# GpSimd's product with C taken for pairs of slots, after VectorE's SBUF operations

## What was changed

GpSimd's product takes two neighbouring slots in one instruction of 128x1024, with C broadcast over the two; the carry copy takes two columns at once. Before the pair's product GpSimd waits for the odd slot's scan and for those VectorE operations that are placed at that odd slot: products with B, half sums for delta, normalisations. VectorE's list has these three kinds first behind the scan. The signals `hc_ready` and `carry_saved` count pairs. `B_DVE` and `B_ACT` name the same split of the products with B as `TD` did.

```diff
-TD = 1
+B_DVE = [(t, 3) for t in range(4)]
+B_ACT = [(t, n) for t in range(4) for n in range(4) if (t, n) not in B_DVE]
...
-        def one_group(b, s):
+        def two_groups(b, s):
...
-            h = hs[:, s % HRING, :]
+            h = hs[:, s % HRING:s % HRING + 2, :]
...
-            pool.wait_ge(h_ready.sem, h_ready.at(b, s + 1))
+            pool.wait_ge(h_ready.sem, h_ready.at(b, s + 2))
...
-                nc.gpsimd.tensor_copy(carry[:, at:at + 1], h[:, last:last + 1]).then_inc(carry_saved.sem, 1)
-                pool.wait_ge(carry_saved.sem, carry_saved.at(b, at + 1))
+                nc.gpsimd.tensor_copy(carry[:, at:at + 2], h[:, :, last]).then_inc(carry_saved.sem, 1)
+                pool.wait_ge(carry_saved.sem, carry_saved.at(b, at // 2 + 1))
...
-            nc.gpsimd.tensor_tensor(h, h, Crep[:, r, :], ALU.mult).then_inc(hc_ready.sem, 1)
+            nc.gpsimd.tensor_tensor(h, h, Crep[:, r:r + 1, :].to_broadcast([P, 2, CH]), ALU.mult) \
+                .then_inc(hc_ready.sem, 1)
...
-            if 0 <= s < SLOTS:
-                one_group(b, s)
+            if 0 <= s < SLOTS and s % 2 == 1:
+                pool.wait_ge(h_ready.sem, h_ready.at(b, s + 1))
+                for r in range(ROUNDS):
+                    for i in range(2):
+                        if at := unit(RSLOTS * r - 9 + 2 * i):
+                            n = len(B_DVE) // 2 * (2 * ROUNDS * at[1] + 2 * r + i + 1)
+                            pool.wait_ge(ubd_ready.sem, ubd_ready.at(at[0], n))
+                for half in range(NH):
+                    if at := unit(-19 + 2 * half):
+                        pool.wait_ge(delta_ready.sem, delta_ready.at(at[0], NH * at[1] + half + 1))
+                for k in range(TILES // 2):
+                    if (row := whole(201 + 2 * k)) is not None:
+                        pool.wait_ge(an_ready.sem, an_ready.at(row, 2 * k + 2))
+            if 0 <= s < SLOTS and s % 2 == 1:
+                two_groups(b, s - 1)
...
             if 0 <= s < SLOTS:
                 scan(b, s)
+            for k in range(TILES // 2):
+                if (row := whole(201 + 2 * k)) is not None:
+                    normalise_sum(row, range(2 * k, 2 * k + 2))
+            for half in range(NH):
+                if at := unit(-19 + 2 * half):
+                    make_delta(*at, half)
             for r in range(ROUNDS):
                 for i in range(2):
                     if at := unit(RSLOTS * r - 9 + 2 * i):
-                        for k in range(2 * TD * i, 2 * TD * (i + 1)):
+                        for k in range(len(B_DVE) // 2 * i, len(B_DVE) // 2 * (i + 1)):
                             times_b(*at, r, k)
...
             for q in range(4):
                 s = 4 * m + q
-                pe.wait_ge(hc_ready.sem, hc_ready.at(b, s + 1))
+                if q % 2 == 0:
+                    pe.wait_ge(hc_ready.sem, hc_ready.at(b, s // 2 + 1))
```

More of the change, by code:

```diff
@@ L245, in mamba @@
     ut_ready = sig("ut_ready", UNITS * NH)
-    uba_ready = sig("uba_ready", UNITS * ROUNDS * 4 * (4 - TD))
-    ubd_ready = sig("ubd_ready", UNITS * ROUNDS * 4 * TD)
+    uba_ready = sig("uba_ready", UNITS * ROUNDS * len(B_ACT))
+    ubd_ready = sig("ubd_ready", UNITS * ROUNDS * len(B_DVE))
     b_made = sig("b_made", SLOTS)
@@ L250, in mamba @@
     h_ready = sig("h_ready", SLOTS)
-    carry_saved = sig("carry_saved", 2 * GROUPS)
-    hc_ready = sig("hc_ready", SLOTS)
+    carry_saved = sig("carry_saved", GROUPS)
+    hc_ready = sig("hc_ready", SLOTS // 2)
     skip_mm = sig("skip_mm", UNITS * NH)
@@ L355, in spread_c @@
                 sp.sem_inc(sp_ticks.sem, 1)
-            sp.wait_ge(hc_ready.sem, hc_ready.at(b, GROUPS * (u - 1) + RSLOTS * (r + 1)))
+            sp.wait_ge(hc_ready.sem, hc_ready.at(b, (GROUPS * (u - 1) + RSLOTS * (r + 1)) // 2))
             sp.sem_inc(sp_ticks.sem, 1)
@@ L659, in times_b @@
         def times_b(b, u, r, k):
-            t, n = divmod(k, 4 - TD)
+            t, n = B_ACT[k]
             if k == 0:
@@ L708, in step @@
                     if at := unit(RSLOTS * r - 10 + i):
-                        per = 4 * (4 - TD)
+                        per = len(B_ACT)
                         for k in range(per * i // 6, per * (i + 1) // 6):
@@ L864, in times_b @@
         def times_b(b, u, r, k):
-            t, n = divmod(k, TD)
-            n += 4 - TD
+            t, n = B_DVE[k]
             if k == 0:
@@ L881, in scan @@
                 at = d * GROUPS + g
-                dve.wait_ge(carry_saved.sem, carry_saved.at(b, at + 1))
+                if g % 2 == 0:
+                    dve.wait_ge(carry_saved.sem, carry_saved.at(b, at // 2 + 1))
                 initial = carry[:, at:at + 1]
@@ L953, in step @@
                     gate_y(*at, half)
-                if at := unit(-19 + 2 * half):
-                    make_delta(*at, half)
             if at := unit(-21):
@@ L967, in step @@
                     stats_gated(row, range(2 * k, 2 * k + 2))
-                if (row := whole(201 + 2 * k)) is not None:
-                    normalise_sum(row, range(2 * k, 2 * k + 2))
             if s > FIRST and (row := whole(-72)) is not None:
@@ L1076, in turn_back @@
             if k == 0:
-                pe.wait_ge(uba_ready.sem, uba_ready.at(b, 4 * (4 - TD) * (ROUNDS * u + r + 1)))
-                pe.wait_ge(ubd_ready.sem, ubd_ready.at(b, 4 * TD * (ROUNDS * u + r + 1)))
+                pe.wait_ge(uba_ready.sem, uba_ready.at(b, len(B_ACT) * (ROUNDS * u + r + 1)))
+                pe.wait_ge(ubd_ready.sem, ubd_ready.at(b, len(B_DVE) * (ROUNDS * u + r + 1)))
             own, before = b_buffer(s)
```

## What the kernel has to compute

```python
dA = jnp.exp(delta[..., None] * A)
dBx = delta[..., None] * Bm[:, :, None, :] * xp[..., None]
def step(h, inp):
    dAt, dBxt, ct = inp
    h = dAt * h + dBxt
    return (h, jnp.einsum('bdn,bn->bd', h, ct))
```

## Baseline

| | |
|---|---|
| median of 3 runs | 2777.09 us (2776.92 to 2777.23) |
| profiled execution, its time and span | 2774.91 us, 2773.2 us |
| busy, whole span: VectorE, ScalarE, GpSimd, TensorE | 80%, 75%, 72%, 74% |
| first and last scan begin at | 75.1 us, 2148.5 us |
| product with B on VectorE (L872), 512: shortest, median, longest | 320, 576, 1435 ns |
| half sum for delta (L861), 64: shortest, median, longest | 665, 1406, 1768 ns |
| carry copy on GpSimd (L479), 512 | 235 ns mean |

### Its profile

The page is one execution under the profiler, slowest core; times in us unless marked ns, Lnnn a source line. Parts: engine busy times, 40 slices in busy tenths (PEclk is TensorE's granted clock), DMA queues, the critical chain, the costliest instruction groups (busy, mean ns, idle before and its releaser), DMA issues. The chain is left out here.

```text
span 2773.2 us, 42982 instructions
## 1 busy us (share of the span) xinstructions
PE 2047.9 (74%) x10777; PEld 1176.6 (42%) x10777; DVE 2211.0 (80%) x3360; ACT 2080.5 (75%) x4152; POOL 2001.4 (72%) x2204
## 2 busy tenths in 40 slices
PE   4777888777777877877788778877777524999930
PEld 2334443333344443433344434433343323999920
DVE  3898989888998999898889888988899554555753
ACT  4989898889888888888888889888987101656621
POOL 1778778778777787778787877877878265654776
PEclk9999899989989999999999999999989655999965
DMA  7322222222222222232222222222222335776832
GB/s 248 70 67 56 58 70 54 62 59 73 55 66 56 70 62 60 61 80 67 67 61 64 62 56 73 54 62 55 66 62 54 95 127 187 251 252 239 266 96 65
DMA packets 157612, 257.05 MB, mean 93 GB/s; under 512 B 24348, under 2 KB 66520, under 8 KB 157016
## 3 DMA queue, kind: packets, MB, share of 16 engines
q1 hardware_dynamic: 148888, 225.11, 29.3%
q0 software_dynamic: 8192, 16.79, 2.1%
q10 hardware_dynamic: 256, 12.06, 1.3%
HBM read 199.33 MB, written 66.60 MB: 96 GB/s over the span
## 5 line engine op out<-in xcount | busy, mean ns | idle before, releaser
L483 POOL TENSOR_TENSOR hs<-hs,Crep 128x512 f32<-128x512 f32 x1024 | 1315.2, 1295 | 230.5 <-DVE hs L887 186.6
L1082 PE MATMUL bb<-ident,uB 128*128 128x128 f32 x4096 | 660.7, 292 | 401.1 <-DVE hs L887 377.4
L1082 PEld LDWEIGHTS bb<-ident,uB 128*128 128x128 f32 x4096 | 474.6, 147 | 911.0 <-DVE hs L887 621.9
L679 ACT ACTIVATE da<-Drep,negA 128x512 f32<-128x512 f32 x1024 | 727.3, 716 | 113.9 <-DVE hs L887 77.4
L666 ACT ACTIVATE uB<-uT,BT 128x256 f32<-128x256 f32 x1536 | 690.0, 499 | 11.7 <-PE bb L1082 11.0
L887 DVE TENSOR_TENSOR_SCAN hs<-da,bb 128x512 f32<-128x512 f32 x512 | 602.9, 1204 | 106.3 <-issue 64.2
L887 DVE TENSOR_TENSOR_SCAN hs<-da,carry,bb 128x512 f32<-128x512 f32 x512 | 631.1, 1262 | 45.6 <-issue 31.9
L1098 PE MATMUL Y<-hs,red 128*32 128x512 f32 x2048 | 392.6, 678 | 32.2 <-POOL hs L483 32.2
L872 DVE TENSOR_SCALAR uB<-uT,BT 128x256 f32<-128x256 f32 x512 | 355.0, 733 | 3.1 <-ACT uT L656 3.1
L1023 PE MATMUL W<-x2T,Wk 128*128 128x512 f32 x512 | 243.3, 599 | 5.3 <-DVE Wk L829 5.3
L456 POOL TENSOR_TENSOR w1p<-ex,w1p 128x512 f32<-128x512 f32 x64 | 81.3, 1271 | 188.3 <-ACT w1p L643 188.3
(11 more groups left out here) (192 smaller groups left out, 2846.8 us busy)
## 6 DMA issues: line engine op xcount, KB each, us to landing
Drep<-delta_scratch SPq DMA_DIRECT2D x256, 256.0 KB, 4.6
Crep<-c_scratch SPq DMA_DIRECT2D x512, 64.0 KB, 2.1
w1s<-w1tab_scratch SPq DMA_DIRECT2D x46, 512.0 KB, 3.7
wbuf<-wtab_scratch SPq DMA_DIRECT2D x46, 450.0 KB, 4.6
delta_scratch<-lg SPq DMA_DIRECT2D x64, 256.0 KB, 2.0
xtile<-xg_scratch SPq DMA_DIRECT2D x46, 256.0 KB, 2.9
yg_scratch<-ytile SPq DMA_DIRECT2D x46, 256.0 KB, 2.3
xn<-in_L_attn_x SPq DMA_DIRECT2D x8, 512.0 KB, 6.7
```

What stands on the lines that cost most here:

```text
L483: nc.gpsimd.tensor_tensor(h, h, Crep[:, r, :], ALU.mult).then_inc(hc_ready.sem, 1)
L679: nc.scalar.activation(da[:, s % DEEP, :], Drep[:, k, :], ACT.Exp, scale=negA[:, at:at + 1]) \
L1082: last = nc.tensor.transpose(bb[:, own, P * t:P * t + P], uB[:, r % 2, t, k, :], ident[:, :])
```

## A guess before measuring

The prediction took VectorE to set the scan stage's pace (busy 531.66 of 600 us). Of about 250 us removable (204 plus about 47) it counted half, 120 us off: 2655 us, between 2565 and 2745, faster with 0.84.

## Measured

New time over old: 0.9858, so faster.

The change makes the kernel 1.4% faster: 2739.97 us (2736.0 to 2744.15, 4 runs) against 2777.16 us, a ratio of 0.9858 (95% interval 0.9839 to 0.9876). That is 37 us, where 122 were forecast.

The account below looks back on a forecast made before the run.

Parts of the forecast that it names:

- VectorE's SBUF operations are held up by GpSimd's product, and starting the product after them takes stalls away: Scan stage: two products with B took 0.59 us just ahead of GpSimd's product, 1.71 us where they met two running products.
- The products with B fall from 355.0 to 151 us and the half sums for delta by 47 us, together 250 us, and half of it arrives: VectorE in the scan stage: 204 us plus about 47 us removable, about 250 us together; half counted, 120 us off.
- the tail of the pair's product: GpSimd's pair, with waits and carry copy, slightly outlasts two scans, so VectorE's next operations meet its end; no separate size.
- one halving: Of about 250 us removable from VectorE, half was counted as arriving: 120 us off, giving 2655 us.
- the 47 us: VectorE's 64 half sums for delta: 1,406 to 665 ns each, about 47 us saved.
- ScalarE, in bursts, and TensorE end many of VectorE's waits: Scan stage: ScalarE, 88% busy, allows at most 12%, about 250 us, and its bursts end many waits; TensorE's reduction is delayed.
- The later product delays TensorE's reduction and so the transposes: TensorE's list: the reduction stands ahead of the next transposes and comes later; part of why only half the saving was counted.
- The way to the slower side, with 330 us of waits for TensorE: TensorE holds back transposes at 256 reductions by 1.28 us each, 330 against 250 us saved: about 2855 us; slower given 0.12.

## Afterwards

### Why the prediction was right in kind and three times too large

The main cause of the measured outcome is that GpSimd no longer starts its product just ahead of VectorE's operations on SBUF (the products with B, the half sums for delta, the normalisations). This relieved VectorE of 114 us of stalls, and waits in front of the scans took back 73 us of them. That leaves 41 us, against 37 us measured.

- *VectorE's SBUF operations are held up by GpSimd's product, and starting the product after them takes stalls away: right.* With the pairs and the new order of VectorE's list kept but GpSimd's waits left out, VectorE's products with B rose from 355.0 us to 481.5 us and the kernel took 2870.58 us, 3.2% more than before. With the waits and the order but single products it took 2755.49 us, 0.9% less. GpSimd's start behind VectorE's operations is the cause of the gain; pairs without it are a loss, and on top of it they give about half a per cent.
- *The products with B fall from 355.0 to 151 us and the half sums for delta by 47 us, together 250 us, and half of it arrives: this is the step that failed.* Measured were 104 us and 10 us, 114 in all. The prediction named the tail of the pair's product, the part that still runs when VectorE comes to its next operations, but gave it no term of its own: one halving stood for the tail, ScalarE and TensorE together. What still held VectorE up kept 136 of the 250 us, and longer waits of the scans took 73 us of the rest. The product takes 2.365 us, and the copy and the waits come on top; two scans take 2.4 us. So VectorE reaches its next operations while the product still runs (two took 1.10 us where they take 0.6 us undisturbed), and the two engines wait for each other in a cycle of 3.24 us. When the product left out half of each slot's steps, it was mostly over in time: the products with B fell to 160.4 us, near the 151 us forecast, and the kernel took 2641.71 us, 5.0% less than before. VectorE was then busy for 114 us less than in the change, while the scans idled no less. So with a shorter product a saving of the size forecast is there; how much of it is the tail, and how much that GpSimd is less behind with its other work, is not parted. A smaller slip lies in the 47 us: they were worked from the median of the half sums (1,406 ns), but 64 of them were busy for 81.6 us and 64 of the shortest take 42.6 us, so 39 us at most could go.
- *ScalarE, in bursts, and TensorE end many of VectorE's waits: right.* The scans' waits took 73 of the 114 us: those for the decay rose from 10.8 to 38.2 us and those for the transposes from 44.4 to 83.9 us. ScalarE's burst with the softplus is real: without its two table loads a unit (82 us) the kernel before falls by about 75 us. The change falls by about 53 us only, since there GpSimd's part of the softplus puts off its pair product, which then holds the half sums for delta (71.3 to 115.0 us). So in that stretch ScalarE and GpSimd both stand ready to end the wait.
- *The later product delays TensorE's reduction and so the transposes: seen, but not shown to cost.* With the reductions one slot later the kernel took 2733.57 us, not clearly different from the change, and the scans idled as long (228 us), 82 us of it now for the reductions. What ends these waits for good stays open. TensorE's granted clock was also a little lower after the change (0.92 of full speed between 600 and 1200 us, in place of 0.94); its part in the longer waits for the transposes was not measured.
- *The way to the slower side, with 330 us of waits for TensorE, did not come about.* All waits in front of the scans together rose by 73 us.

The Trainium skill, "SBUF — State Buffer", section "Who interferes with whom", says that GpSimd and some VectorE instructions exclude each other for a whole instruction, and that the one issued first goes on while the other waits. The trace agrees: a product with B, 320 ns at its shortest, lasted up to 2476 ns after the change, while the pair's product lay between 2343 and 2454 ns.

### What to carry to other kernels

An engine that looks busy may be standing behind another: compare an operation's shortest and longest times before counting its busy time as work. If two engines exclude each other, set the order between them, and then ask whether the longer instruction is over before the shorter ones come round again; count only the stalls that lie outside its tail. A stall that is removed is worth what the next wait leaves of it, so read the idle time in front of the pacing operation after the change as well as the busy time.

### What the runs showed of the hardware

- One GpSimd instruction of 128x1024 took 2365 ns (median), two of 128x512 took 2 x 1277 ns. The difference, 189 ns, is an estimate of what each instruction costs apart from its length.
- Where the product came first, VectorE was held up. In the run with pairs and no waits a product with B took up to 2515 ns, and the pair's product 2367 ns in the median. GpSimd's operations were stretched at times too: in that run the longest pair's product took 2876 ns, and in the change without table loads GpSimd's part of the softplus, 1.28 us for the first half, took 1.74 us for the second, where it ran beside a half sum for delta that had been held until then.
- VectorE's scan, which reads one input from PSUM, was not seen to be held up by the product that runs beneath it: without a carry it lay between 1178 and 1223 ns after the change, and between 1183 and 1222 ns before.
